# A selective-scan kernel on 8 cores: the drive of 14 of 32 steps scaled as transposed rows by ScalarE and transposed into PSUM by TensorE

### Which function is being tuned?

```python
x_dbl = jnp.einsum('bkdl,kcd->bkcl', xs, x_proj_w)
dts, Bs, Cs = x_dbl[:, :, :DT_R], x_dbl[:, :, DT_R:DT_R + N], x_dbl[:, :, DT_R + N:]
delta = jax.nn.softplus(jnp.einsum('bkrl,kdr->bkdl', dts, dt_w) + dt_b[None, :, :, None])
A = -jnp.exp(A_logs).reshape(K, DN, N)
def step(h, inp):
    u_l, d_l, B_l, C_l = inp
    dA = jnp.exp(d_l[..., None] * A)
    h = h * dA + (d_l * u_l)[..., None] * B_l[:, :, None, :]
    y = jnp.einsum('bkdn,bkn->bkd', h, C_l)
    return (h, y)
...
return ys + D[None, :, :, None] * xs
```

### What was edited?

In 14 of 32 steps (`ACTED`, the even steps from 4 to 30) the drive is made in another way. Seven times a chunk TensorE transposes du, and B and C together, into rows by position, and ScalarE copies them to `du_rows` and `b_rows`. For each of these steps ScalarE multiplies the du rows by B, which is then a scale for each partition, in eight activations of 128x192; TensorE transposes the twelve blocks of 128x128 into PSUM, tile c into `b_bank` and tiles ab into the last bank of `drive` and `second`; VectorE scans from there. 14 steps (the odd ones from 3 to 29) stay pooled, instead of 20, and 4 are left plain. The ring of decays is 3 deep instead of 2, and ScalarE writes the window edges itself. The counts of idle matmuls change by the table of passes.

```diff
-RING = 2
+RING = 3
 CRING = 4
 STATES = 5
 PLACES = 3
 LAG = 3
 STAGES = 2
 SKIP_A, SKIP_B = 6, 24
-POOLED = (3, 4, 5, 7, 8, 10, 11, 12, 14, 15, 17, 18, 20, 21, 23, 24, 26, 27, 29, 30)
-TURNED = min(s for s in POOLED if s >= NS // 2)
+POOLED = tuple(range(3, 30, 2))
+ACTED = tuple(range(4, 31, 2))
+DRIVEN = [s for s in range(NS) if s not in ACTED]
+BLOCKS = T // 128
+SCALE_PARTS = 2 * BLOCKS
+SCALE_AT = {s - 3 + a: (s, range(a * BLOCKS, (a + 1) * BLOCKS)) for s in ACTED for a in range(2)}
...
+        ("turn", 2): (5,), ("turn", 3): (8,), ("turn", 4): (13,), ("turn", 5): (19,), ("turn", ROWS): (22,),
+        ("turn", 0): (27,), ("turn", 1): (29,),
...
+        ("turn", 5): (20,), ("prep", PROJ): (20,), ("dt", 0): (21,), ("dt", 1): (23,),
         ("prep", GATE_A): (24,), ("prep", GATE_B): (25,), ("prep", MEAN): (27,), ("prep", VAR): (29,), ("post", 2): (31,),
+        ("turn", 2): (5,), ("turn", 3): (8,), ("turn", 4): (13,), ("turn", ROWS): (22,), ("turn", 0): (27,), ("turn", 1): (29,),
...
+def second_user(s):
+
+    return max(r - wrap for wrap in (0, NS) for r in POOLED + ACTED if r - wrap < s)
...
-OWN, KEEP, ROOM = 10.5, 17, 20
-PASSES = {("prep", RANK): 8, ("prep", PROJ): 8, ("post", 0): 8, ("post", 1): 8, ("post", 2): 16}
+OWN, KEEP, ROOM = 10.5, 15, 19
+PASSES = {("turn", n): 2 for n in range(ROWS + 1)} | {("prep", RANK): 8, ("prep", PROJ): 8, ("post", 0): 8, ("post", 1): 8, ("post", 2): 16}
...
-        decay = sb("decay", [128, 2, RING, TILES, T])
+        decay = sb("decay", [128, RING, TILES, T])
         hs = sb("hs", [128, STATES, TILES, T])
         c_all = sb("c_all", [128, CRING, T])
         b_all, drive_c = sb("b_all", [128, 2, T]), sb("drive_c", [128, 2, T])
         zeros = sb("zeros", [128, 2], BF16)
+        du_rows = sb("du_rows", [128, 2, BLOCKS, DN])
+        b_rows = sb("b_rows", [128, 2, BLOCKS, K, N])
+        drive_rows = sb("drive_rows", [128, BLOCKS, TILES, 2, DB])
 
 
         acted = hs[0:C].rearrange("c s n t -> c (s n) t")[:, 0:CHUNKS, :]
 
 
         b_bank = ps("b_bank", [128, T])
-        second = ps("second", [128, T])
+        drive = ps("drive", [128, TILES + 1, T])
+        second = drive[:, TILES, :]
...
+            def bank_free(c, s):
+
+                if s == 0 and c == 0:
+                    return
+                if s and s - 1 in ACTED:
+                    pe.wait_ge(scanned, at(c, NS, s))
+                else:
+                    pe.wait_ge(driven, driven_no(c, s))
+
             def choose_b(c, s):
+                if s in ACTED:
+                    turn_drive(c, s)
+                    return
                 k, n = STEPS[s]
-                if s or c:
-                    pe.wait_ge(driven, at(c, NS, s))
+                bank_free(c, s)
                 if s == 0:
                     pe.wait_ge(prep_act, at(c, PA, ACT_PROJ))
                 ranks = slice(32 * k, 32 * k + 32)
                 pe.matmul(b_bank[:, :], sel[ranks, n, :], proj[ranks, c % 2, :], start=True, stop=True).then_inc(b_ready, 1)
+
+            def turn_drive(c, s):
+
+                def turn_tile(dst, t):
+                    for b in range(BLOCKS):
+                        i = pe.transpose(dst[:, b * 128:(b + 1) * 128],
+                                         drive_rows[:, b, t, :, :].rearrange("p h n -> p (h n)"), ident[:, :])
+                    return i
+
+                pe.wait_ge(scaled, SCALE_PARTS * (acted_no(c, s) + 1))
+                bank_free(c, s)
+                turn_tile(b_bank, 2).then_inc(turned_c, 1)
+                pe.wait_ge(scanned_ab, at(c, NS, s - 1))
+                pe.wait_ge(scanned, at(c, NS, s - 1))
+                turn_tile(drive[:, 2, :], 0)
+                pe.wait_ge(scanned, at(c, NS, s))
+                turn_tile(second, 1).then_inc(turned_ab, 1)
...
+            def turn(c, n):
+
+                take_bank(rows_out, at(c, NV + 1, TURN_OF[n] + 1))
+                if n < NV:
+                    pe.wait_ge(dt_pool, at(c, NV, n + 1))
+                else:
+                    pe.wait_ge(prep_act, at(c, PA, ACT_PROJ))
+                for b in range(BLOCKS):
+                    src = stage[:, n % STAGES, 1, b * 128:(b + 1) * 128] if n < NV else proj[:, c % 2, b * 128:(b + 1) * 128]
+                    i = pe.transpose(work[:, b * 128:(b + 1) * 128], src, ident[:, :])
+                i.then_inc(rows_full, 1)
...
+            def behind(c, s):
+
+                if s in SCALE_AT:
+                    scale_rows(c, *SCALE_AT[s])
+
+            def scale_rows(c, s, parts):
+
+                k, n = STEPS[s]
+                for part in parts:
+                    half, b = part // BLOCKS, part % BLOCKS
+                    if part == 0:
+                        act.wait_ge(rows_out, at(c, NV + 1, 1 + max(TURN_OF[ROWS], *(TURN_OF[v] for v, (j, kind) in enumerate(DELTAS)
+                                                                                 if j == (k // 2 * 2 if kind else k)))))
+                        act.wait_ge(turned_ab, acted_no(c, s))
+                    act.activation(drive_rows[:, b, :, half, :], du_rows[:, k % 2, b, :].rearrange("p (t n) -> p t n", t=TILES),
+                                   ACT.Identity, scale=b_rows[:, c % 2, b, k, half * NPAIRS + n:half * NPAIRS + n + 1]).then_inc(scaled, 1)
+
+            def turn(c, n):
+
+                act.wait_ge(rows_full, at(c, NV + 1, TURN_OF[n] + 1))
+                blocks = work[:, :].rearrange("p (b h n) -> p b h n", b=BLOCKS, h=2)
+                if n == ROWS:
+                    i = act.activation(b_rows[:, c % 2, :, :, :], work[:, :].rearrange("p (b k n) -> p b k n", b=BLOCKS, k=K)[:, :, :, 0:N],
+                                       ACT.Copy)
+                elif DELTAS[n][1]:
+                    i = act.activation(du_rows[:, :, :, DA:DN].rearrange("p h b n -> p b h n"), blocks, ACT.Copy)
+                else:
+                    i = act.activation(du_rows[:, DELTAS[n][0] % 2, :, 0:DA], work[:, :].rearrange("p (b n) -> p b n", b=BLOCKS), ACT.Copy)
+                i.then_inc(rows_out, 1)
 
             def decays(c, s):
                 k, n = STEPS[s]
                 back = k // 2
@@ -649,17 +754,23 @@
                     unit_ready(act, c, k)
                 if s >= RING or c:
                     step_done(act, at(c, NS, s - RING + 1))
-                if s in (POOLED[0], TURNED):
-                    edge = decay_c[:, :].rearrange("p (w t) -> p w t", t=L)[:, :, back * (L - 1)]
-                    act.activation(edge, zeros[:, 0:1].broadcast_to([128, NP]), ACT.Copy).then_inc(edged, 1)
+                slot = decay[:, at(c, NS, s) % RING, :, :]
+                windows = lambda a: a.rearrange("p n (w t) -> p n w t", t=L)
+                if s % (NS // 2) < RING and (c or s >= RING):
+                    act.activation(windows(slot)[:, :, :, back * (L - 1)], zeros[:, 0:1].broadcast_to([128, TILES * NP]).rearrange(
+                        "p (n w) -> p n w", n=TILES), ACT.Copy).then_inc(edged, 1)
+                src = windows(dd[:, place_no(c, k) % PLACES, :, 0, :])
+                lo, hi = (0, L - 1) if back else (1, L)
                 for t in range(TILES):
-                    if t == TILES - 1 and s in POOLED and s - 1 in POOLED:
-                        act.wait_ge(scanned, at(c, NS, s))
-                    dst = decay_c[:, :] if t == TILES - 1 and s in POOLED else decay[:, back, s % RING, t, :]
-                    dst = dst.rearrange("p (w t) -> p w t", t=L)
-                    src = dd[:, place_no(c, k) % PLACES, t, 0, :].rearrange("p (w t) -> p w t", t=L)
-                    lo, hi = (0, L - 1) if back else (1, L)
-                    i = act.activation(dst[:, :, lo:hi], src[:, :, lo:hi], ACT.Exp, scale=a_neg[:, k, t, n:n + 1])
+                    dst = windows(slot)
+                    if t == TILES - 1 and s in POOLED:
+                        dst = windows(decay_c.rearrange("p (n t) -> p n t", n=1))
+                        last = second_user(s)
+                        if c or last >= 0:
+                            act.wait_ge(scanned if last % NS in POOLED else scanned_ab, at(c, NS, last + 1))
+                        act.activation(dst[:, 0, :, back * (L - 1)], zeros[:, 0:1].broadcast_to([128, NP]), ACT.Copy).then_inc(edged, 1)
+                    i = act.activation(dst[:, 0 if t == TILES - 1 and s in POOLED else t, :, lo:hi], src[:, t, :, lo:hi], ACT.Exp,
+                                       scale=a_neg[:, k, t, n:n + 1])
                 i.then_inc(decay_ready, 1)
...
-                dve.wait_ge(b_ready, at(c, NS, s + 1))
-                slot, pooled = at(c, NS, s) % STATES, s in POOLED
+                slot, ring = at(c, NS, s) % STATES, at(c, NS, s) % RING
+                pooled, acted, behind_acted = s in POOLED, s in ACTED, s - 1 in ACTED
 
                 def drive_of(tiles, done):
                     dve.tensor_tensor(drive[:, tiles, :], dd[:, place_no(c, k) % PLACES, tiles, 1, :],
@@ -823,26 +937,36 @@
```

(79 more changed lines are left out.)

### What did one profiled run look like?

The page is one execution under the profiler, slowest core; times in us unless marked ns, Lnnn a source line. Parts: engine busy times, 40 slices in busy tenths (PEclk is TensorE's granted clock), DMA queues, the critical chain, the costliest instruction groups (busy, mean ns, idle before and its releaser), DMA issues. The chain is left out here.

```text
span 1523.1 us, 14132 instructions; the slowest of 8 cores (1515.7 to 1523.1 us)
## 1 busy us (share of the span) xinstructions
PE 1327.3 (87%) x4079; PEld 383.7 (25%) x4079; DVE 1309.2 (86%) x1063; ACT 938.5 (62%) x1329; POOL 1222.5 (80%) x540
## 2 busy tenths in 40 slices
PE   3689899989999999998999899899998888955886
PEld 1122222222222222222222222222222222212432
DVE  2089999999999999999999999999999999813464
ACT  3666675767576756685767566756675654214574
POOL 3079998989898989899999999999988999711252
PEclk9779998999999999899999999999899999956998
DMA  5345455655455535544445445545544454111000
GB/s 155 90 110 145 131 132 118 142 129 142 114 146 138 140 102 142 140 123 120 138 137 142 112 138 147 131 115 133 146 117 132 127 156 110 48 31 29 1 1 21
DMA packets 91719, 174.00 MB, mean 114 GB/s; under 512 B 19637, under 2 KB 21017, under 8 KB 91514
## 3 DMA queue, kind: packets, MB, share of 16 engines
q1 hardware_dynamic: 91642, 173.11, 43.3%
HBM read 118.00 MB, written 4.65 MB: 81 GB/s over the span
## 5 line engine op out<-in xcount | busy, mean ns | idle before, releaser
L899 POOL TENSOR_TENSOR hs<-hs,c_all 128x1536 f32<-128x1536 f32 x256 | 881.9, 3449 | 97.1 <-DVE hs L823 84.0
L823 DVE TENSOR_TENSOR_SCAN hs<-decay,drive 128x1024 f32<-128x1024 f32 (+1 forms) x352 | 686.8, 1973 | 0.0
L662 ACT ACTIVATE decay<-dd,a_neg 128x504 f32<-128x504 f32 x608 | 395.3, 706 | 226.0 <-DVE hs L823 225.0
L816 DVE TENSOR_TENSOR drive<-dd,b_bank 128x1024 f32<-128x1024 f32 (+1 forms) x352 | 369.9, 1076 | 46.0 <-PE b_bank L476 30.2
L476 PE MATMUL b_bank<-proj,sel 32*128 32x512 f32 x512 | 293.5, 653 | 97.0 <-DVE drive L816 96.1
L490 PE MATMUL y_a<-hs,fold 128*64 128x512 f32 x1024 | 303.8, 655 | 3.8 <-POOL hs L899 3.3
L914 POOL TENSOR_TENSOR drive_c<-dd,b_all 128x512 f32<-128x512 f32 x160 | 204.4, 1277 | 0.0
L823 DVE TENSOR_TENSOR_SCAN hs<-second,drive_c 128x512 f32<-128x512 f32 x160 | 194.2, 1214 | 0.0
L466 PE MATMUL y_a<-zeros 128*128 128x512 bf16 x701 | 189.3, 401 | 0.0
L476 PEld LDWEIGHTS b_bank<-proj,sel 32*128 32x128 f32 x512 | 76.1, 186 | 324.4 <-DVE drive L816 263.1
L533 PE MATMUL work<-pad,w_tap 97*128 97x512 f32 x270 | 144.1, 666 | 2.9 <-POOL pad L923 2.9
(11 more groups left out here) (183 smaller groups left out, 953.6 us busy)
## 6 DMA issues: line engine op xcount, KB each, us to landing
c_all<-crow_scratch SPq DMA_DIRECT2D x512, 128.0 KB, 3.2
dd<-stage SPq DMA_DIRECT2D x192, 256.0 KB, 4.6
b_all<-crow_scratch SPq DMA_DIRECT2D x320, 128.0 KB, 3.2
crow_scratch<-proj SPq DMA_DIRECT2D x8, 256.0 KB, 3.5
image<-in_x SPq DMA_DIRECT2D x4, 384.0 KB, 6.8
act_scratch<-hs SPq DMA_DIRECT2D x1, 1536.0 KB, 7.4
hact<-act_scratch SPq DMA_DIRECT2D x8, 192.0 KB, 3.2
hprep<-act_scratch SPq DMA_DIRECT2D x7, 192.0 KB, 4.5
```

The source lines that it names most:

```text
L662: i = act.activation(dst[:, :, lo:hi], src[:, :, lo:hi], ACT.Exp, scale=a_neg[:, k, t, n:n + 1])
L816: dve.tensor_tensor(drive[:, tiles, :], dd[:, place_no(c, k) % PLACES, tiles, 1, :], b_bank[:, :].rearrange("p (o t) -> p o t", o=1).broad ...
L823: dve.tensor_tensor_scan(dst, dec, drv, 0.0, ALU.mult, ALU.add).then_inc(done, 1)
L899: pool.tensor_tensor(r, r, c_all[:, at(c, NS, s) % CRING, :].rearrange("p (o t) -> p o t", o=1).broadcast_to([128, TILES, T]), ALU.mult).t ...
```

### How fast was the old version?

| | of the profiled execution |
|---|---|
| time, span of the slowest core | 1525.8 us, 1523.1 us |
| spans of the 8 cores | 1515.7 to 1523.1 us |
| TensorE (PE) busy | 1327.3 us (87%) |
| VectorE (DVE) busy | 1309.2 us (86%) |
| GpSimd (POOL) busy | 1222.5 us (80%) |
| ScalarE (ACT) busy | 938.5 us (62%) |
| mean granted TensorE clock | 0.924 |

### Did it help?

Run time went up by 13.1%.

The kernel after takes 1727.57 us (median of 4 runs, 1724.89 to 1731.28), the kernel before 1525.62 us in the same comparison: ratio 1.1305, 95% interval 1.124 to 1.1371. It is 13% slower, 202 us.

A forecast was written before the change was run, and what follows sets the result against it. ScalarE was to become the bound: 155 to 162 us a chunk plus 3 to 8 us of waits, about 164 us against 157, so 8 x 7 = 56 us more. Predicted 1580 us, range 1505 to 1645.

The forecast's parts named there:

- Step 1: VectorE in the chunks: the drive leaves it in 14 of 32 steps, so it needs 137 us a chunk, 20 less.
- Step 2: ScalarE in the chunks: scalings at 0.38 to 0.44 us each, plus copies and edge writes, make 155 to 162 us a chunk.
- Step 3: ScalarE's waits for the shared bank's scan, stretched table-load steps and light pairs waiting for VectorE: 3 to 8 us a chunk added.
- Step 4: TensorE in the chunks: it trades selections for transposes and comes out about even.
- Step 5: Scalings under 0.28 us back to back, side work in ScalarE's gaps: chunks about 148 us, kernel 1455 us.

### Why was the prediction wrong?

**The direction was right, the size was not.** The prediction said slower, 1580 us, and 1505 to 1645 us as the range; the kernel took 1727.57 us, 202 us more than before.

**The main cause.** It is ScalarE's new scalings of the du rows. With all of them left out, and every transpose, every copy of rows and every other wait in place, the kernel took 1526.7 us (one run), the time of before. So 200 of the 202 us come with 896 scalings of 0.371 us, 333 us of busy time, and with the two waits that hang on them. (A turned step is one of the 14 whose drive is scaled as rows and transposed. The rest of the change has parts that seem to cancel: with no turned step at all, but the row copies and six fewer pooled steps in place, the kernel took 1585.05 us in one run.)

They cost this much because ScalarE lost its slack and got into a mutual wait with TensorE. TensorE stands at the head of its queue for the last scalings of a turned step (148.4 us in all). The side matmuls, those that prepare the next chunk and finish the last one, stand behind its transposes, and ScalarE waits for these side matmuls (78.4 us ahead of the softplus alone, 35.2 before the change) before it comes to the next scalings. Two runs with exactly the same work show that the position matters and not only the amount: with all scalings one step earlier the kernel took 1667.43 us, with the side matmuls ahead of the transposes 1667.16 us, and with both moves 1645.36 us. So order alone gives 82 of the 200 us back. TensorE's transposes have a part in it too: with the scalings in place and three of four transposes of the turned steps left out, the kernel took 1669.23 us, 58 less.

How the other 118 us split between ScalarE's plain load and orders that were not tried stays open; no run kept the scalings and took only TensorE's wait for them away. The lower granted clock (0.90 in the middle chunks, 0.96 before and 0.94 without scalings) is not most of it: for the same matmuls TensorE was busy 8 us a chunk longer than without scalings, where the chunk grew by 28 us, and the move of the scalings gave its 60 us with the clock no higher.

**Step 1, VectorE's saving: right.** Forecast were 137 us a chunk in place of 157, from drives that leave VectorE; it was busy 132.6 us a chunk in four middle chunks, 152.2 before. The 20 us are there as busy time and nowhere in the time: VectorE's idle rose from 3.8 to 54.1 us a chunk.

**Step 2, ScalarE's load: somewhat too high.** Forecast were 0.38 to 0.44 us for a scaling and 155 to 162 us a chunk in all, which was to make ScalarE the bound. It was 0.371 us and 147.9 us. That would even have fitted under the old 156 us. The engine that was to be the bound was busy only 79% of the chunk.

**Step 3, the added waits: this is the term that failed.** The prediction added 3 to 8 us a chunk to ScalarE's busy sum for its waits. ScalarE's idle in the chunk was 38.7 us. The forecast named steps that a table load stretches and waits for VectorE, above all for the PSUM bank that a pooled step's last exponential shares with a turned step (27.0 us in the whole kernel). It left out the waits for TensorE, and there they were: of the 38.7 us 35.5 ended with TensorE and 3.0 with VectorE. The error was one of method: ScalarE was summed up as a queue that runs nearly freely and is paced by one scan, while each side step is a round trip (matmul, table load, activation, table load, and then the scaling that TensorE waits for).

A part of this stood in the trace of before. ScalarE was idle 50.7 us a chunk there, but only 32.4 of them were waits for VectorE, time in which ScalarE was early; 17.5 us were waits for TensorE's side matmuls, which no work on ScalarE need shorten. The 42.6 us that the change added to ScalarE's busy time are more than 32.4. Busy time before, these waits and the added work sum to 165.4 us a chunk; most of the 21 us from there to 186.6 are waits for TensorE that the change itself brought (35.5 - 17.5 = 18.0).

**Step 4, "TensorE is about even": wrong twice.** In busy time the transposes of the turned steps took 208 us, against 127 us of selections that fell away (293.5 to 166.8 us), and the row transposes took 38 us more. TensorE's whole busy time rose by 61 us only (1327.3 to 1388.6), since the change also cut the idle matmuls from 701 to 311, 189.3 to 100.6 us. And TensorE's new place in the chain was not priced at all: VectorE waited 218.9 us for selections after the change, 30.2 before. Before, the bank of the selection was free as soon as VectorE had made the drive, with both scans still ahead; in a turned step it is free only after the first scan, and up to two folds of 1.0 to 1.1 us stand before the selection. In the timeline of the kernel without scalings the first scan ends and frees the bank at 620.70, and the selection comes behind a side matmul and two folds, at 622.95:

```profile
619.50 1.20 DVE L939 TENSOR_TENSOR_SCAN hs<-decay,b_bank 128x512 f32<-128x512 f32 x1
...
621.08 1.08 PE L552 MATMUL y_a<-hs,fold 128*64 128x512 f32 x4
...
621.99 1.03 PE L552 MATMUL y_b<-hs,fold 128*64 128x512 f32 x4
...
622.95 1.12 PE L522 MATMUL b_bank<-proj,sel 32*128 32x512 f32 x2
...
624.11 1.23 DVE L932 TENSOR_TENSOR drive<-dd,b_bank 128x1024 f32<-128x1024 f32 x1 [1.24 <-PE b_bank L522]
```

**Step 5, the strongest way to faster, 1455 us, if scalings were cheap and side work fell into ScalarE's gaps: it would not have come true even with free scalings.** With no scaling at all the kernel took 1526.7 us. The last chunk, which prepares no next one, took 141.5 us there, close to the 137 us of VectorE's sum; the chunks with side work took 158.6 us. So the side work is part of what stands in the way, not the steps alone. TensorE's amount of work is not most of it, as far as runs at a lower clock can tell: with a quarter of the transposes and no scaling the kernel took 1502.32 us, and with no scaling and no idle matmuls 1530.79 us. Nor does one simple change of order open it: with no scaling and the selection moved ahead of the folds VectorE's wait for selections fell from 116.6 to 46.2 us, and the kernel took 1614.49 us; VectorE then waited 40.0 us and more for the folds, which came late, and longer for ScalarE's decays. Which handoffs make up this floor stays open.

**Why side work matters now.** Before the change a middle chunk took 156.2 us and the last one, with less side work, 155.4 us: side work was free, as ScalarE waited 283 us in all for VectorE ahead of its decays. After it they took 186.6 and 153.1 us. The change is slightly good for the last chunk and bad for all others.

The Trainium skill, page "Trainium Architecture — The Big Picture", section "Inside one NeuronCore", says that each engine has its own instruction stream and that they meet only at semaphores. The timeline after agrees: TensorE's transposes start at 787.68, after a wait of 4.47 us that ScalarE's scalings end at 787.63. The gate matmul is behind them in TensorE's own stream; it needs nothing of them, and its bank was read out at 784.82, but it starts only at 790.43.

The Trainium skill, page "ScalarE: Activation LUTs", section "What ACT_TABLE_LOAD costs", gives about 1283 ns for a table load and about 1380 ns for a drain at each switch of sets. The load is 1283 ns in this trace too. The drain does not show here, and the measurement decides: in the timeline after, a load starts at 782.92, a gate activation and a second load follow, and the next scaling starts at 786.13, so the three took 3.21 us at a stretch, and 1.28 + 0.60 + 1.28 are 3.16 us.

### What carries over to other kernels?

An engine with a third of its time idle has slack only as long as nobody waits for it: before giving it work, ask of each new instruction who stands at the head of a queue for it, and which of that queue's later work the engine itself waits for. Where two in-order queues wait for each other in turn, their times add up, and a sum of busy times with a small allowance misses that: here the allowance was 3 to 8 us a chunk and the idle time 38.7 us. Count as slack only the idle time that ends with the engine that sets the pace, and not what ends with a third one. Compare a stretch with side work and one without it in the trace of before: if they take the same time, the side work lives on slack, and that is what a change of this kind spends.

### What did the runs show that I had not expected?

- An order that looks plainly better can lose much: without scalings, the selection ahead of the folds took 70 us off one wait and made the kernel 88 us slower.
- Making TensorE do less went with a lower granted clock: with a quarter of the transposes the cores showed 0.853 to 0.864, where the kernel after the change showed 0.887 to 0.898; without scalings and idle matmuls 0.892 to 0.898, against 0.916 to 0.919 without scalings alone.
- The frame of the change (row copies, six steps plain that were pooled, edges, new counts of idle matmuls), with no step turned, took 1585.05 us, 59 us more than before, in one run at a clock of 0.874 to 0.878. Its last chunk, with less side work, was slow as well (165.9 us, 155.4 before).
